# Split weights of the routed experts kept in DRAM and loaded per block, and the Gelu cast shared between two engines

## The edit

The split of the nine experts' weights is done by GpSimd in the graph convolution's stage. Each split expert, with its biases, goes to a DRAM scratch of 9 x 128 x 2064 numbers. In the block stage the sync queue loads W1 and W2 of the block's expert (516 KB each) from there into the two buffers, in place of ScalarE's copies. The order of issues on that queue is: rows of n, W1 of n, W2 of n, rows of n+1, and so on. The high part of the Gelu output is cast by ScalarE for three of four chunks and by VectorE for the fourth. The shared expert's weights and biases are loaded from the same scratch.

```diff
@@ -63,6 +63,8 @@
 FFN0_COLS = E0 * 3 * D + E0 * 2 + D
 LSTM_COLS = SKIPS * 8 * D + SKIPS * 8
 EW = 2 * FK * D
+BP = 8
+HW = 2 * FK * D + BP
 FFN1_COLS = (E1 + 1) * EW + (E1 + 1) * (FK + 1)
 
@@ -182,6 +184,7 @@
         s_fill = kept_sem("s_fill")
         rows_dram = nc.dram_tensor("rows_scratch", (SLOTS, ROW), F32, kind="Internal").ap()
         outs_dram = nc.dram_tensor("outs_scratch", (2 * TOKENS + SLOTS, D), F32, kind="Internal").ap()
+        split_dram = nc.dram_tensor("split_scratch", (E1 + 1, P, 2 * HW), F32, kind="Internal").ap()
         s_out = kept_sem("s_out")
         s_chain = kept_sem("s_chain")
         chained = [0]
@@ -1148,6 +1151,9 @@
         v1 = take(2, W)
         h1T = take(2, W)
         v2 = take(2, W)
+        raw = [take(EW) for _ in range(2)]
+        raw_bias = take((E1 + 1) * (FK + 1))
+        parts_out = [take(2, HW, dt=F32R) for _ in range(2)]
 
         with nc.Block() as block:
@@ -1164,9 +1170,55 @@
             h2_ready = steps("g_h2_ready", 2)
             psT, psV1, psM1, psV2, psM2 = banks[0:2], banks[2], banks[3], banks[4], banks[5]
+            s_raw = [sem(f"s_raw{i}") for i in range(2)]
+            s_bias = sem("s_bias")
+            parts_set = sem("parts_set")
+            raw_low = sem("raw_low")
+            parts_sent = [sem(f"parts_sent{i}") for i in range(2)]
+
             @block.sync
             def _(sp):
                 sp.dma_start(lstm_sb, lstm).then_inc(s_lstm, 16)
+                sp.dma_start(raw_bias, ffn1[:, (E1 + 1) * EW:FFN1_COLS]).then_inc(s_bias, 16)
+
+                def load(e):
+                    if e >= 2:
+                        sp.wait_ge(raw_low, e - 1)
+                    sp.dma_start(raw[e % 2], ffn1[:, e * EW:(e + 1) * EW]).then_inc(s_raw[e % 2], 16)
+
+                def send(e):
+                    sp.wait_ge(raw_low, e + 1)
+                    sp.dma_start(split_dram[e], parts_out[e % 2].rearrange("p l c -> p (l c)").bitcast(F32))\
+                        .then_inc(parts_sent[e % 2], 16)
+
+                for e in range(E1 + 1):
+                    load(e)
+                    if e >= 1:
+                        send(e - 1)
+                send(E1)
+                for u in range(2):
+                    sp.wait_ge(parts_sent[u], 16 * ((E1 + 2 - u) // 2))
+
+            @block.gpsimd
+            def _(pool):
+                at = FK * D
+                pool.wait_ge(s_bias, 16)
+                for e in range(E1 + 1):
+                    u = e % 2
+                    full = raw[u].rearrange("p (l c) -> p l c", l=2)
+                    both = raw_bias[:, e * (FK + 1):(e + 1) * (FK + 1)]
+                    pool.wait_ge(s_raw[u], 16 * (e // 2 + 1))
+                    if e >= 2:
+                        pool.wait_ge(parts_sent[u], 16 * (e // 2))
+                    else:
+                        nc.gpsimd.memset(parts_out[u][:, :, 2 * at:HW].bitcast(F32), 0.0).then_inc(parts_set, 1)
+                        pool.wait_ge(parts_set, 2 * e + 1)
+                    nc.gpsimd.tensor_copy(parts_out[u][:, 0, 2 * at:2 * at + FK].bitcast(F32), both[:, 0:FK])
+                    nc.gpsimd.tensor_copy(parts_out[u][:, 1, 2 * at:2 * at + 1].bitcast(F32), both[:, FK:FK + 1])
+                    nc.gpsimd.tensor_copy(parts_out[u][:, :, 0:at], full).then_inc(parts_set, 1)
+                    pool.wait_ge(parts_set, 2 * e + 2 if e < 2 else e + 3)
+                    nc.gpsimd.tensor_tensor(parts_out[u][:, :, at:2 * at], full, parts_out[u][:, :, 0:at].bitcast(F32),
+                                            ALU.subtract).then_inc(raw_low, 1)
             @block.vector
             def _(dve):
@@ -1502,15 +1554,13 @@
         finish_rstd("3")
         free(3)
         take = carve()
-        WB = take(E1, 4, FK * D, dt=F32R)
-        biases = take(E1 + 1, FK + 1)
         slot = take(B, 3, dt=I32)
         pairw = take(2, B)
         owner = take(BLOCKS, dt=I32)
         take = carve()
-        WS = take(4, FK * D, dt=F32R)
+        WS = take(2, HW, dt=F32R)
         take = carve()
-        raw = take(2, EW)
+        own_f = take(BLOCKS)
         logits1 = take(B, E1)
         prob1 = take(B, E1)
         tq1 = take(B, E1)
...
@@ -1569,17 +1606,6 @@
 
                 over_groups(dve, body, ahead=4)
 
-            @block.gpsimd
-            def _(pool):
-                for e in range(E1 + 1):
-                    part = parts(e)
-                    full = raw[:, e % 2, :].rearrange("p (l c) -> p l c", l=2)
-                    pool.wait_ge(s_raw[e % 2], 16 * (e // 2 + 1))
-                    nc.gpsimd.tensor_copy(part[:, :, 0, :], full).then_inc(high_ready, 1)
-                    pool.wait_ge(high_ready, e + 1)
-                    nc.gpsimd.tensor_tensor(part[:, :, 1, :], full, part[:, :, 0, :].bitcast(F32), ALU.subtract)\
-                        .then_inc(low_ready, 1)
-
             @block.scalar
             def _(act):
                 xnT_ready.open(act)
...
@@ -1901,10 +1934,8 @@
 
         free(2)
         take = carve()
-        w1s = [take(2, FK * D, dt=F32R) for _ in range(2)]
-        w2s = [take(2, FK * D, dt=F32R) for _ in range(2)]
-        b1s = [take(FK) for _ in range(2)]
-        b2s = [take(1) for _ in range(2)]
+        w1s = [take(HW, dt=F32R) for _ in range(2)]
+        w2s = [take(HW, dt=F32R) for _ in range(2)]
         xrow = [take(NQ, ROW) for _ in range(2)]
         xT = [[take(W, dt=F32R) for _ in range(2)] for _ in range(2)]
         gf = [take(W) for _ in range(2)]
...
@@ -1940,11 +1972,12 @@
             outs_sent = steps("b_outs_sent", 2)
             high_ready = steps("b_high_ready", 2)
             low_ready = steps("b_low_ready", 2)
-            w1_ready = steps("b_w1_ready", 2)
-            w2_ready = steps("b_w2_ready", 2)
+            w1_loaded = [sem(f"b_w1_loaded{u}") for u in range(2)]
+            w2_loaded = [sem(f"b_w2_loaded{u}") for u in range(2)]
             up_done = steps("b_up_done", 2 * FK)
             gelu_ready = steps("b_gelu_ready", 2 * FK)
-            ghigh_ready = steps("b_ghigh_ready", 2 * FK)
+            ghigh_act = steps("b_ghigh_act", 2)
+            ghigh_dve = steps("b_ghigh_dve", 2)
             split_ready = steps("b_split_ready", 2 * FK)
             down_done = steps("b_down_done", 2 * FK)
             y_ready = steps("b_y_ready", 2)
@@ -1966,9 +1999,25 @@
                     sp.dma_start(xrow[u], rows_dram.rearrange("(n q p) c -> p n q c", p=P, q=NQ)[:, bass.ds(n, 1)])\
                         .then_inc(loaded[u], 16)
 
+                def load_weights(q, u):
+                    n = q * 2 + u
+                    m = q * (2 * FK) + ((u - 2) * FK + FK - 1)
+                    e = sp.value_load(owner[0:1, bass.ds(n, 1)], min_val=0, max_val=E1 - 1)
+                    sp.wait_ge(up_done.sem, up_done.done(m))
+                    sp.wait_ge(gelu_ready.sem, gelu_ready.done(m))
+                    sp.dma_start(w1s[u].bitcast(F32), split_dram[bass.ds(e, 1), :, 0:HW].rearrange("e p c -> p (e c)"))\
+                        .then_inc(w1_loaded[u], 16)
+                    sp.wait_ge(down_done.sem, down_done.done(m))
+                    sp.wait_ge(y_ready.sem, y_ready.done(n - 2))
+                    sp.dma_start(w2s[u].bitcast(F32),
+                                 split_dram[bass.ds(e, 1), :, HW:2 * HW].rearrange("e p c -> p (e c)"))\
+                        .then_inc(w2_loaded[u], 16)
+
                 with sp.Fori(0, BLOCKS // 2) as q:
                     load(q, 0)
+                    load_weights(q, 0)
                     load(q, 1)
+                    load_weights(q, 1)
 
             @block.gpsimd
             def _(pool):
@@ -2015,19 +2064,19 @@
                     m = q * (2 * FK) + (v * FK + k)
                     if k == 0:
                         pe.wait_ge(low_ready.sem, low_ready.done(q * 2 + v))
-                        pe.wait_ge(w1_ready.sem, w1_ready.done(q * 2 + v))
+                        pe.wait_ge(w1_loaded[u], (q + v // 2) * 16 + 16)
                     pe.wait_ge(gelu_ready.sem, gelu_ready.done(m - FK))
-                    product(psU[k][:, :], w1s[u][:, 0, chunk(k)], w1s[u][:, 1, chunk(k)], xT[u][0], xT[u][1], True, True)\
+                    product(psU[k][:, :], w1s[u][:, chunk(k)], w1s[u][:, low_chunk(k)], xT[u][0], xT[u][1], True, True)\
                         .then_inc(up_done.sem, 1)
 
                 def down(q, u, k):
                     n = q * 2 + u
                     m = q * (2 * FK) + (u * FK + k)
                     if k == 0:
-                        pe.wait_ge(w2_ready.sem, w2_ready.done(n))
+                        pe.wait_ge(w2_loaded[u], q * 16 + 16)
                         pe.wait_ge(y_ready.sem, y_ready.done(n - 2))
                     pe.wait_ge(split_ready.sem, split_ready.done(m))
-                    product(psO[u][:, :], w2s[u][:, 0, chunk(k)], w2s[u][:, 1, chunk(k)], gs[k][0], gs[k][1],
```

(88 more changed lines are left out.)

## What the kernel has to compute

```python
def _L1_ffn_ref(x, Wr, W1s, b1s, W2s, b2s, W1p, b1p, W2p, b2p):
    B, S, D, F, E, K = (8, 1024, 128, 512, 8, 2)
    gelu = lambda t: jax.nn.gelu(t, approximate=False)
    shared = gelu(x @ W1s + b1s) @ W2s + b2s
    rw = jax.nn.softmax(x @ Wr, axis=-1)
    topw, topi = jax.lax.top_k(rw, K)
    topw = topw / jnp.sum(topw, axis=-1, keepdims=True)
    mask = jnp.sum(jax.nn.one_hot(topi, E, dtype=topw.dtype) * topw[..., None], axis=-2)
    h = gelu(jnp.einsum('bsd,edf->bsef', x, W1p) + b1p)
    priv = jnp.einsum('bsef,efd->bsed', h, W2p) + b2p
    routed = jnp.einsum('bsed,bse->bsd', priv, mask)
    return shared + routed
```

## The kernel as it stood

| what | value |
| --- | --- |
| time, median of 3 runs | 2849.39 us (2844.48 to 2851.38) |
| span of the profiled execution | 2847.5 us |
| TensorE (PE) busy | 2368.5 us, 83% |
| VectorE (DVE) busy | 2164.7 us, 76% |
| ScalarE (ACT) busy | 1700.3 us, 60% |
| GpSimd (POOL) busy | 612.7 us, 22% |
| routed blocks, first to last Gelu | 2264.0 to 2739.6 us, 288 Gelu instructions of 686 ns |
| DMA moved | 118.83 MB, mean 42 GB/s |

### Its profile

One profiled execution on the slowest core, in us unless ns is written; L12 is line 12 of the kernel. 1 busy time (PEld: TensorE's weight loads), 2 busy tenths in 40 slices (PEclk: granted clock), 3 DMA queues, 4 the chain that ended last, 5 costly groups with the idle time before them and its releaser, 6 DMA issues. The chain is left out here.

```text
span 2847.5 us, 52537 instructions
## 1 busy us (share of the span) xinstructions
PE 2368.5 (83%) x13188; PEld 1954.8 (69%) x13188; DVE 2164.7 (76%) x5293; ACT 1700.3 (60%) x2826; POOL 612.7 (22%) x600
## 2 busy tenths in 40 slices
PE   3997986999999999789898996827777799999950
PEld 3995953888888889567797773315565577777740
DVE  7666965778788865777787889776665699999969
ACT  1551333888888734778787873403333488888840
POOL 0000000000000000000000002217777456666640
PEclk7997997999999999999999995858888899999975
DMA  3000000910000000000000001001111122222239
GB/s 138 0 0 0 0 18 21 226 28 0 0 0 0 0 30 0 0 0 0 1 0 1 0 1 38 29 13 52 50 49 50 45 79 80 78 81 81 77 89 313
DMA packets 135205, 118.83 MB, mean 42 GB/s; under 512 B 13040, under 2 KB 119664, under 8 KB 133872
## 3 DMA queue, kind: packets, MB, share of 16 engines
q1 hardware_dynamic: 113136, 73.60, 10.1%
q0 software_dynamic: 17408, 36.21, 3.8%
q10 hardware_dynamic: 4608, 8.39, 0.8%
HBM read 54.12 MB, written 64.03 MB: 41 GB/s over the span
## 5 line engine op out<-in xcount | busy, mean ns | idle before, releaser
L251 PE MATMUL bank<-t 128*128 128x512 f32 (+1 forms) x2008 | 833.3, 415 | 82.4 <-DVE t L1410 70.7
L252 PE MATMUL bank<-t 128*128 128x512 f32 (+1 forms) x2008 | 784.0, 390 | 0.0
L253 PE MATMUL bank<-t 128*128 128x512 f32 (+1 forms) x2008 | 783.1, 390 | 0.0
L251 PEld LDWEIGHTS bank<-t 128*128 128x128 f32 x2008 | 391.9, 195 | 191.8 <-issue 67.8
L253 PEld LDWEIGHTS bank<-t 128*128 128x128 f32 x2008 | 390.2, 194 | 77.2
L252 PEld LDWEIGHTS bank<-t 128*128 128x128 f32 x2008 | 392.3, 195 | 54.5
L1377 ACT ACTIVATE t<-bank,t 128x512 f32<-128x512 f32 (+1 forms) x504 | 295.3, 640 | 89.2 <-PE bank L253 66.0
L1979 POOL DMA_INDIRECT outs_scratch<-t x288 | 297.1, 1031 | 212.2 <-DMA outs_scratch<-t 103.2
L1744 POOL DMA_INDIRECT rows_scratch<-t x256 | 263.9, 1031 | 188.0 <-DVE t L1781 107.2
L2099 ACT ACTIVATE t<-bank,t 128x512 f32<-128x512 f32 x288 | 197.7, 686 | 45.0 <-PE bank L253 44.6
L1134 POOL COPY t<-t 128x24 f32 x32 | 20.4, 639 | 912.8 <-PEq L77 488.9
(11 more groups left out here) (240 smaller groups left out, 4120.9 us busy)
## 6 DMA issues: line engine op xcount, KB each, us to landing
rows_scratch<-fill SPq DMA_DIRECT2D x72, 264.0 KB, 6.1
t<-rows_scratch SPq DMA_DIRECT2D x72, 264.0 KB, 2.9
t<-outs_scratch SPq DMA_DIRECT2D x64, 256.0 KB, 4.2
X<-xT_dram SPq DMA_DIRECT2D x8, 1024.0 KB, 14.0
out_dram<-X ACTq DMA_DIRECT2D x32, 256.0 KB, 3.9
t<-ffn_dram SPq DMA_DIRECT2D x9, 512.0 KB, 3.5
outs_scratch<-t POOLq DMA_INDIRECT x288, 2.3
rows_scratch<-t POOLq DMA_INDIRECT x256, 2.3
```

The costliest lines, as they stand in the source:

```text
L251: nc.tensor.matmul(dst, w_low, x_high, start=start, stop=False)
L252: nc.tensor.matmul(dst, w_high, x_low, start=False, stop=False)
L253: return nc.tensor.matmul(dst, w_high, x_high, start=False, stop=stop)
```

## Measured

Change in run time: +16.8%.

The kernel with the change takes 3326.82 us (median of 4 runs, 3322.03 to 3330.68) against 2846.93 us (4 runs): 1.168 of the kernel before, 95% interval 1.1664 to 1.1697. That is 480 us more. The profiled execution has a span of 3326.2 us against 2847.5.

The account below looks back on a forecast made before the run. TensorE was taken to bound the routed blocks, with the row load's order on the sync queue reaching the path: 2849 + 270 (pauses) + 30 (clock) gives about 3150 us, range 3040 to 3250.

Parts of the forecast that it names:

- TensorE as the limit: Stage over the 72 routed blocks: TensorE bounds it, busy 99.74 of 100 us at a granted clock of 1.00.
- the relief of ScalarE and VectorE off the path: Routed blocks: weight copies and casts that ScalarE (88.71 us busy) and VectorE (94.37) give up do not shorten the path.
- everything but the row load under 10 us together: Copies and casts given up, plus the split moved to another stage on GpSimd: under 10 us from all together.
- the row load held behind the output: Sync queue: rows of block n+2 wait behind W2 of n+1, hence output of n-1; 3.3 to 4.6 us a block.
- the 270 that went into the sum: Pauses of TensorE in about 70 routed blocks, put at 230 to 320 us, entered the sum as 270 us.
- two issues of 0.37 us: Sync queue after the output: 0.37 us for each of two issues, ahead of 2.9 us of landing for the rows.
- some 30 us for a clock that falls in the pauses: Block stage: a lower granted clock in TensorE's pauses adds some 30 us to the kernel.
- a window with a granted clock of 0.82: Profile evidence for the clock term: at shares of busy time like 74% the granted clock was 0.82.

## Review

### Why the prediction was right and where it was wrong

The main cause of the 480 us is the order of issues on the sync queue. The row load of a block stands behind the W2 load of the block before it, and that waits for an output which comes just when TensorE wants the rows. Asking for the rows ahead of that wait, and changing nothing else, brought the kernel from 1.168 to 1.0253 of the kernel before; putting that one wait into the kernel before, with no other part of the change, made it 254 us slower (3112.09 against 2857.86).

Split by what was undone one after the other, the block stage went from 970.3 us to 555.6 (order), 531.1 (casts back on VectorE) and 462.0 us (weight loads of 8 KB a block in place of 1032 KB), where the kernel before has 475.6: order 415 us, casts 24, traffic 69. The order in which they are undone matters: the casts given back alone, with the queue as in the change, shortened the stage by 14.5 us only.

Point by point:

- The prediction had TensorE as the limit, and so the relief of ScalarE and VectorE off the path. For ScalarE's weight copies this is right in sign, with a small error: with order, casts and traffic all out of the way the stage was 13.6 us shorter than before. TensorE's 99.74 of 100 us had hidden a gap of 0.2 us once a block, where two matmuls followed 0.42 in place of 0.23 us apart (at 2500.36 and 2500.78 us in the kernel before), as the durations overlap; in 72 blocks that is 14 us. For the Gelu casts it is wrong: moving them to ScalarE lengthened the stage.
- It put everything but the row load under 10 us together. The router stage was 21 us shorter, since GpSimd's split no longer ran beside VectorE's normalising, and the stages ahead of it 4.8 us longer, 3.4 of them up to the end of the graph convolution, where the split ran now. Too small to matter, but mis-sized.
- It had the row load held behind the output, for a pause of 3.3 to 4.6 us in about 70 blocks, 230 to 320 us. That is right in mechanism and nearly in size: measured were 4.5 us a block, 320.2 us in all, the upper end of the bounds and not the 270 that went into the sum. One reason is a slip of addition. The bounds name two issues of 0.37 us but hold one; with both they are 3.7 to 5.0 us, 260 to 350 us, and the measured pause lies inside. The two issues also stood 0.92 us apart and not 0.37. With the row load issued ahead of W2's 516 KB, behind the same wait, the pause was 2.7 us: so about 1.8 of the 4.5 us came from the place behind W2, and the rest from the wait.
- It added some 30 us for a clock that falls in the pauses, and this is the step that failed. TensorE's busy time for the same work went from 6.65 to 8.48 us a block, 1.8 us in 72 blocks, about 132 us. Nearly all of it is the clock, as the kernel with only the order mended, at a granted clock of 1.00, had 6.8 us a block. The prediction took the clock as a small addition to a pause. But here the pause comes in every block, and after each one about six matmuls run at 1.2 GHz (0.42 us from start to start in place of 0.23) before the clock rises. The Trainium skill, in "TensorE: Matmul & The Clock Gate", section "HAM oscillation — how this bites in real kernels", tells of a loop in which each wait for a DMA makes the next stretch of matmuls start at the lower clock, every time round; the trace agrees, with a granted clock of 0.62 from 2703.0 to 2707.4 us after one such pause and 0.99 in the 5 us behind it.
- Not in the sum at all: waits of TensorE inside the block, 0.6 us a block or 46 us in the kernel with the change. They are laid to the hand-over of the Gelu cast (VectorE now waits for ScalarE's cast, ScalarE for VectorE's low part before it may overwrite the buffer), since with the casts back on VectorE and nothing else changed they were gone (18.7 us between 2300 and 2700 us, then none).

320 + 132 + 46 less 17.6 us of earlier start make 480 us, the 480 measured; that it fits to the microsecond is chance, as each term is rounded or taken from 400 us of the stage. The range stopped at 3250. Its own upper pause and its 30 us make 3199, which left 51 us for 102 us more of clock and 46 us of hand-over. The prediction names a window with a granted clock of 0.82 but has no step from it to 30 us; what was wanted is the extra time that the same matmuls need.

### What to carry to other kernels

A queue that issues several loads in turn gives each of them all the waits of those ahead of it. Before a load is put into such a queue, write down for each issue the moment when its wait ends and the moment when its data are wanted; the loads belong in the order in which their waits end. And a pause that comes back in every turn of a loop is to be priced at the pause plus what the same matmuls need longer at the lower clock. This second part isn't in proportion to the pause. With 4.5 us of pause in each block, slow matmuls followed every one of 65 pauses, and the busy time rose by 1.8 us a block. With the wait alone in the kernel before, the pause was 2.5 us, they followed 37 of 66, and it was 1.2 us. With the rows issued ahead of W2 but behind the same wait, it was 2.7 us, 16 of 66 and 0.7 us. Why two pauses so alike differ in this is not shown.

### What the runs showed of the hardware that was not expected

VectorE's normalising instructions (128x128 float32, SBUF to SBUF) are much slower while GpSimd splits the weights. The groups of VectorE between 1700 and 1800 us of the kernel before, with GpSimd busy for 30 us of it, and then between 1800 and 1900, with GpSimd idle:

```profile
L232 DVE TENSOR_SCALAR t<-X,MEAN,RSTD 128x128 f32 (+1 forms) x40 | 36.7, 985 | 0.9 <-PEq L77 0.7 <-PE bank L245 0.2
...
L232 DVE TENSOR_SCALAR t<-X,MEAN,RSTD 128x128 f32 x88 | 24.5, 342 | 6.3 <-PE bank L245 4.8
```

The mean goes from 342 to 985 ns. With the split moved into the graph convolution, the same instruction has a mean of 342 ns in the router stage; in the convolution, between 1030 and 1090 us, it went from 340 to 578 ns. The Trainium skill, in "SBUF — State Buffer", section "SBUF: two separate sides", says that VectorE and GpSimd share a pair of ports by a lock: a VectorE instruction in a mode that uses two ports, or with two inputs in SBUF, and a GpSimd instruction hold it for their whole length, and the one that comes second is blocked. The trace agrees with blocking: of the 40 instructions the median is still 345 ns, but the longest takes 2515 ns, a little under GpSimd's longest instruction (2.35 us) and VectorE's own work (0.34 us) together. Whether this instruction runs in such a mode no run here shows.

Removing the waits inside the block, with the pause left in, lowered the clock: with the casts back on VectorE those waits went from 0.6 us a block to nothing, about eight slow matmuls followed each pause in place of six, and the mean granted clock went from 0.87 to 0.75, at 13.7 us a block in place of 13.6. Why the clock is lower there is not settled by these runs.
